# Last pass of a graph layer on one core: the normalised tile is split into f16 halves in SBUF and transposed by DMA

### Which function is being tuned?

```python
xn = layer_norm(x, ln_g, ln_b)
logits = jnp.einsum('bsd,de->bse', xn, Wg)
probs = jax.nn.softmax(logits, axis=-1)
top_p, top_i = jax.lax.top_k(probs, TOP_K)
conf = top_p / top_p.sum(-1, keepdims=True)
h = jax.nn.gelu(jnp.einsum('bsd,edh->bseh', xn, W1) + b1)
o = jnp.einsum('bseh,ehd->bsed', h, W2) + b2
sel = jnp.take_along_axis(o, top_i[..., None], axis=2)
combined = jnp.einsum('bskd,bsk->bsd', sel, conf)
return layer_norm(x + combined, out_g, out_b)
```

### Which lines change?

The 4 TensorE transposes of x2 and their PSUM bank are gone. ScalarE now reads x1 a second time and writes the normalised tile's high f16 half to SBUF, VectorE subtracts it from x2 in SBUF for the low half, and one DMA transposes both halves (128 rows of 1,024 f16 values) into `xT`. The halves are made, and the DMA is issued, two tiles ahead of the first layer, with two buffers of each. The freed bank is a second one for the logits. The best two are now read before the gelu. All the lists but the loads' offsets are put into another order: attention comes ahead of the first layer on TensorE, norm1 near the front on ScalarE, the norm's factors ahead of the offset on GpSimd, where the power of the first factor is computed by itself ahead of that of the second.

```diff
-        xT_hi = a.sb("c_xT_hi", [P, R, D], F16)
-        xT_lo = a.sb("c_xT_lo", [P, R, D], F16)
+        x16 = keep.g[:].rearrange("p a n -> p (a n)").bitcast(F16).rearrange("p (b h n) -> p b h n", b=R, h=2)
+        a.at += TO_32_BYTES
+        xT = a.sb("c_xT", [P, R, 2, D], F16)
...
-        ps_x = m.ps("cp_x", [P, D])
-        ps_z = m.ps("cp_z", [P, D])
+        ps_z = m.ps("cp_z", [P, R, D])
...
+                def transpose(t):
+                    b = t.slot(R)
+                    sp.wait_ge(sem["x_lo_ok"], t.n + 1)
+                    stand_alone(sp)
+                    if t.base >= R:
+                        sp.wait_ge(sem["z_ps"], t.n + 1 - R)
+                    stand_alone(sp)
+                    sp.dma_start_transpose(xT[:, b].rearrange("p a (k n) -> p (a k) n", k=KD),
+                                           x16[:, b].rearrange("p a n -> p (a n)")).then_inc(xT_in[b], 16)
...
-                over_tiles(sp, X, [(9, load), (-10, store)])
+                over_tiles(sp, X, [(9, load), (2, transpose), (-10, store)])
...
-                def x2_transposes(t):
-                    pe.wait_ge(sem["x2_ok"], t.n + 1)
-                    if t.base >= 1:
-                        pe.wait_ge(sem["xT_lo_ok"], t.n)
-                    for k in range(KD):
-                        last = nc.tensor.transpose(ps_x[:, k * P:(k + 1) * P],
-                                                   x2[:, t.slot(X), k * P:(k + 1) * P], keep.ident[:])
-                    last.then_inc(sem["xT_ps"], 1)
-
                 def first_layer(t):
                     b = t.slot(R)
-                    pe.wait_ge(sem["xT_lo_ok"], t.n + 1)
-                    if t.base >= 1:
-                        pe.wait_ge(sem["best_at_ok"], t.n)
-                    nc.tensor.matmul(ps_z[:, 0:ZC], f.ones[:], f.zb16[:], start=True, stop=False)
+                    if t.base >= R:
+                        pe.wait_ge(sem["gelu_ok"], t.n + 1 - R)
+                    nc.tensor.matmul(ps_z[:, b, 0:ZC], f.ones[:], f.zb16[:], start=True, stop=False)
+                    pe.wait_ge(xT_in[b], 16 * (t.uses(R) + 1))
                     for k in range(KD):
-                        for n, (xs, ws) in enumerate(((xT_hi, f.w1_hi), (xT_lo, f.w1_hi), (xT_hi, f.w1_lo))):
-                            last = nc.tensor.matmul(ps_z[:, 0:ZC], xs[:, b, k * P:(k + 1) * P], ws[:, k, :],
+                        for n, (half_of_x, ws) in enumerate(((0, f.w1_hi), (1, f.w1_hi), (0, f.w1_lo))):
+                            last = nc.tensor.matmul(ps_z[:, b, 0:ZC], xT[:, b, half_of_x, k * P:(k + 1) * P], ws[:, k, :],
                                                     start=False, stop=(k == KD - 1 and n == 2))
                     last.then_inc(sem["z_ps"], 1)
...
-                over_tiles(pe, X, [(-5, h_transposes), (0, first_layer), (1, x2_transposes), (-5, second_layer),
-                                   (7, attention)])
+                over_tiles(pe, X, [(-5, h_transposes), (7, attention), (0, first_layer), (-5, second_layer)])
...
                 def low_x2(t):
                     b = t.slot(R)
-                    dve.wait_ge(sem["xT_hi_ok"], t.n + 1)
-                    nc.vector.tensor_tensor(xT_lo[:, b, :], ps_x[:], xT_hi[:, b, :], ALU.subtract
-                                            ).then_inc(sem["xT_lo_ok"], 1)
+                    dve.wait_ge(sem["x2_ok"], t.n + 1)
+                    dve.wait_ge(sem["x_hi_ok"], t.n + 1)
+                    nc.vector.tensor_tensor(x16[:, b, 1, :], x2[:, t.slot(X), :], x16[:, b, 0, :], ALU.subtract
+                                            ).then_inc(sem["x_lo_ok"], 1)
 
                 def best_two(t):
                     q = t.slot(X)
-                    dve.wait_ge(sem["gelu_ok"], t.n + 1)
+                    dve.wait_ge(sem["z_ps"], t.n + 1)
                     stand_alone(dve)
-                    nc.vector.max(best[:, q, :], ps_z[:, HC:ZC]).then_inc(sem["best_ok"], 1)
+                    nc.vector.max(best[:, q, :], ps_z[:, t.slot(R), HC:ZC]).then_inc(sem["best_ok"], 1)
...
                 over_tiles(dve, X, [(-10, gain), (-5, low_h), (-10, finish), (6, add_attention), (0, best_two),
-                                    (1, low_x2), (0, best_places), (-5, add_experts),
-                                    (0, pick)])
+                                    (0, best_places), (0, pick), (2, low_x2), (-5, add_experts)])
...
                 def high_x2(t):
-                    b = t.slot(R)
-                    act.wait_ge(sem["xT_ps"], t.n + 1)
+                    b, q, g = t.slot(R), t.slot(X), t.slot(X) // G
                     if t.base >= R:
-                        act.wait_ge(sem["z_ps"], t.n + 1 - R)
-                    nc.scalar.activation(xT_hi[:, b, :], ps_x[:], ACT.Copy).then_inc(sem["xT_hi_ok"], 1)
+                        act.wait_ge(xT_in[b], 16 * t.uses(R))
+                    nc.scalar.activation(x16[:, b, 0, :], x1[:, q, :], ACT.Identity, bias=shift1[:, q:q + 1],
+                                         scale=rs1[:, g, 0, q % G:q % G + 1]).then_inc(sem["x_hi_ok"], 1)
 
                 def gelu(t):
-                    act.wait_ge(sem["z_ps"], t.n + 1)
+                    act.wait_ge(sem["best_at_ok"], t.n + 1)
                     if t.base >= H:
                         act.wait_ge(sem["hT_ps"], t.n + 1 - H)
-                    nc.scalar.activation(hb[:, t.slot(H), :], ps_z[:, 0:HC], ACT.Gelu_apprx_tanh,
+                    nc.scalar.activation(hb[:, t.slot(H), :], ps_z[:, t.slot(R), 0:HC], ACT.Gelu_apprx_tanh,
...
-                over_tiles(act, X, [(-5, high_h), (-6, square2), (0, gelu), (1, high_x2), (6, square1), (0, tanh),
-                                    (2, norm1)])
+                over_tiles(act, X, [(-5, high_h), (-6, square2), (2, norm1), (2, high_x2), (6, square1), (0, gelu),
+                                    (0, tanh)])
...
+                    nc.gpsimd.tensor_scalar(down1[:], of_group(sum1, t), -1.0 / D, None, ALU.mult
+                                            ).then_inc(sem["base1_ok"], 1)
+                    pool.wait_ge(sem["base1_ok"], g * 3 + 2)
+                    nc.gpsimd.tensor_tensor(rs1[:, at, 0, :], base1[:, 0, :], f.powers[:, 0, :], ALU.pow
+                                            ).then_inc(sem["rs1_ok"], 1)
+                    pool.wait_ge(sem["rs1_ok"], g * 2 + 1)
+                    nc.gpsimd.tensor_tensor(of_group(shift1, t), down1[:], rs1[:, at, 0, :], ALU.mult
+                                            ).then_inc(sem["shift1_ok"], 1)
+                    stand_alone(pool)
                     nc.gpsimd.tensor_scalar(base1[:, 1, :], of_group(ssq1, t), 1.0 / D ** 3, EPS,
                                             ALU.mult, ALU.add).then_inc(sem["base1_ok"], 1)
-                    nc.gpsimd.tensor_scalar(down1[:], of_group(sum1, t), -1.0 / D, None, ALU.mult
-                                            ).then_inc(sem["base1_ok"], 1)
                     pool.wait_ge(sem["base1_ok"], g * 3 + 3)
-                    nc.gpsimd.tensor_tensor(rs1[:, at], base1[:], f.powers[:], ALU.pow).then_inc(sem["rs1_ok"], 1)
-                    pool.wait_ge(sem["rs1_ok"], g + 1)
-                    nc.gpsimd.tensor_tensor(of_group(shift1, t), down1[:], rs1[:, at, 0, :], ALU.mult
-                                            ).then_inc(sem["shift1_ok"], 1)
+                    nc.gpsimd.tensor_tensor(rs1[:, at, 1, :], base1[:, 1, :], f.powers[:, 1, :], ALU.pow
+                                            ).then_inc(sem["rs1_ok"], 1)
+                    pool.wait_ge(sem["rs1_ok"], g * 2 + 2)
...
-                    pool.wait_ge(sem["x2_ok"], t.n + 1)
+                    pool.wait_ge(sem["x_hi_ok"], t.n + 1)
...
-                over_tiles(pool, X, [(-4, weigh), (-6, rstd2), (0, offset), (0, shares), (6, rstd1)])
+                over_tiles(pool, X, [(-4, weigh), (-6, rstd2), (6, rstd1), (0, offset), (0, shares)])
```

More of the change, by code:

```diff
@@ L60 @@
 WEIGHTS_AT = 36 * QC
+TO_32_BYTES = 4
 class Tile:
@@ L1627, in third_pass @@
         out_done = m.sems("c_out", R)
+        xT_in = m.sems("c_xT_in", R)
         names = ("a_ps", "x1_ok", "ssq1_ok", "base1_ok", "rs1_ok", "shift1_ok", "ratio_ok", "o_scale_ok",
-                 "x2_ok", "xT_ps", "xT_hi_ok", "xT_lo_ok", "z_ps", "gelu_ok", "best_ok", "best_at_ok",
+                 "x2_ok", "x_hi_ok", "x_lo_ok", "z_ps", "gelu_ok", "best_ok", "best_at_ok",
                  "gap_ok", "shared_ok", "tanh_ok", "share_ok", "picked_ok", "conf_ok", "hconf_ok", "conf_hi_ok",
@@ L1762, in best_places @@
                     stand_alone(dve)
-                    nc.vector.max_index(best_at[:, q, :], best[:, q, :], ps_z[:, HC:ZC]
+                    nc.vector.max_index(best_at[:, q, :], best[:, q, :], ps_z[:, t.slot(R), HC:ZC]
                                         ).then_inc(sem["best_at_ok"], 1)
```

### What did one profiled run look like?

One profiled execution on the slowest core, in us unless ns is written; L12 is line 12 of the kernel. 1 busy time (PEld: TensorE's weight loads), 2 busy tenths in 40 slices (PEclk: granted clock), 3 DMA queues, 4 the chain that ended last, 5 costly groups with the idle time before them and its releaser, 6 DMA issues. The chain is left out here.

```text
span 1070.7 us, 22122 instructions
## 1 busy us (share of the span) xinstructions
PE 993.3 (93%) x5589; PEld 545.5 (51%) x5589; DVE 810.0 (76%) x2130; ACT 722.2 (67%) x1603; POOL 579.1 (54%) x1062
## 2 busy tenths in 40 slices
PE   4899999999999999959998977999999999999983
PEld 3344444444444444424444443666666666666651
DVE  5677777777777777755555574579999998989886
ACT  4877777777777777635554534777777777777752
POOL 4444444333433343324444422778878888888793
PEclk9899999999999999989999988999999999999998
DMA  4599889888788888848888853223333333333112
GB/s 157 141 253 240 243 243 242 246 244 243 242 244 245 244 244 240 220 149 242 238 235 222 205 152 120 60 80 114 105 109 110 101 107 108 110 106 105 66 59 90
DMA packets 180740, 185.29 MB, mean 173 GB/s; under 512 B 101093, under 2 KB 103870, under 8 KB 180408
## 3 DMA queue, kind: packets, MB, share of 16 engines
q1 hardware_dynamic: 175092, 173.83, 54.8%
q0 software_dynamic: 5120, 10.50, 4.6%
q10 hardware_dynamic: 452, 0.10, 0.0%
HBM read 75.05 MB, written 88.51 MB: 153 GB/s over the span
## 5 line engine op out<-in xcount | busy, mean ns | idle before, releaser
L804 PE MATMUL ap_h<-w_hi,a_xT 128*128 128x512 f16 x632 | 190.9, 384 | 11.5 <-DVE w_lo L589 7.6
L818 PE MATMUL ap_qk<-w_hi,a_xT 128*128 128x512 f16 x632 | 188.3, 380 | 0.0
L386 POOL TENSOR_TENSOR a_q<-a_q,a_total 128x256 f32<-128x256 f32 x79 | 54.6, 691 | 134.9 <-DVE a_total L508 134.8
L804 PE MATMUL ap_h<-w_lo,a_xT 128*128 128x512 f16 x316 | 121.5, 385 | 0.0
L818 PE MATMUL ap_qk<-w_lo,a_xT 128*128 128x512 f16 x316 | 119.8, 379 | 0.0
L1697 PE MATMUL cp_z<-k_logits 128*128 128x264 f16 x948 | 119.5, 276 | 0.0
L1728 PE MATMUL cp_o<-k_logits 128*128 128x512 f16 x474 | 115.2, 379 | 0.0
L1676 PE MATMUL cp_a<-k_logits,qT_hi 128*128 128x512 f16 x316 | 107.4, 384 | 2.3 <-PEq L1029 2.3
L1970 POOL TENSOR_TENSOR k_logits<-k_logits 128x512 f32<-128x512 f32 x79 | 108.4, 1373 | 1.6 <-ACT c_x L1817 1.5
L804 PEld LDWEIGHTS ap_h<-w_hi,a_xT 128*128 128x128 f16 x632 | 62.0, 99 | 87.9 <-DMA a_xT<-a_x 13.0
L1697 PEld LDWEIGHTS cp_z<-k_logits 128*128 128x128 f16 x948 | 92.7, 98 | 13.5
(11 more groups left out here) (306 smaller groups left out, 2518.5 us busy)
## 6 DMA issues: line engine op xcount, KB each, us to landing
a_x<-in_x SPq DMA_DIRECT2D x78, 256.0 KB, 2.9
x_table<-a_x SPq DMA_DIRECT2D x78, 256.0 KB, 2.1
y_table<-a_x SPq DMA_DIRECT2D x78, 256.0 KB, 2.0
c_y<-y_table SPq DMA_DIRECT2D x78, 256.0 KB, 2.7
out_x<-k_logits SPq DMA_DIRECT2D x78, 256.0 KB, 2.0
c_y<-x_table SPq DMA_DIRECT2D x40, 256.0 KB, 4.7
h_table<-a_h SPq DMA_DIRECT2D x39, 256.0 KB, 2.0
h_table<-g SPq DMA_DIRECT2D x39, 256.0 KB, 2.0
```

The lines of the kernel that those rows point to most:

```text
L386: nc.gpsimd.tensor_tensor(heads(qb[:, q, :]), heads(qb[:, q, :]), total[:, t.slot(R), :].unsqueeze(2).to_broadcast([P, HEADS, SLICE]), ALU ...
L804: last = nc.tensor.matmul(ps_h[:, b, :], xT[:, b, half, k * P:(k + 1) * P], ws[:, k, D:2 * D], start=(k == 0 and n == 0), stop=(k == KD - ...
L818: last = nc.tensor.matmul(ps_qk[:, b, :], xT[:, b, half, k * P:(k + 1) * P], ws[:, k, 0:D], start=(k == 0 and n == 0), stop=(k == KD - 1 a ...
```

### What were the times without the change?

| what | us |
|---|---|
| time before, median of 3 runs | 1076.12 (1072.78 to 1077.95) |
| the profiled execution's own time | 1072.41 |
| its span | 1070.7 |
| TensorE busy in the span | 993.3 |
| VectorE busy | 810.0 |
| ScalarE busy | 722.2 |
| GpSimd busy | 579.1 |
| first matmul of the last pass starts at | 647.40 |
| chain that ended last: TensorE first layer (L1697), second layer (L1728), attention (L1676) | 9% of the span each |
| same chain: transposes of x2 (L1685) | 3% of the span |

### What was predicted before the run?

VectorE was to bound the last pass at 4.65 us a tile instead of TensorE's 4.92: 0.27 us for 79 tiles is 21 us, 18 net, so 1076 - 18 = 1058 us, 8 times in 10 between 1040 and 1074.

### What happened to the run time?

The kernel now needs 4.6% more time.

The changed kernel takes 1123.2 us (median of 4 runs, 1120.69 to 1128.64) against 1074.45 us for the kernel before (the three runs above and a fourth): a ratio of 1.0459, with a 95% interval of 1.0429 to 1.0489. It is slower by 48.8 us.

A forecast was written before the change was run, and what follows sets the result against it.

The forecast's parts named there:

- TensorE's floor falls to about 4.48 us: Middle of the last pass: without the four transposes, 0.44 us a tile, TensorE's chain falls from 4.92 to about 4.48 us.
- should stay hidden: The DMA replacing the transposes lands in 3.3 us, issued over one round ahead, with DMA engines 33% busy: no waits expected.
- ScalarE's second pass over x1 and the reordering stay below that.: Last pass: ScalarE's added work and the reordered lists were to stay below VectorE's 4.65 us a tile.
- the few microseconds that the sum leaves off: Deduction for the first tile's wait on a DMA and waits the reordered lists don't fill: 21 us becomes 18 net.
- makes VectorE 4.65 us, about the new period: VectorE's 4.45 us a tile plus 0.2 for the low half, overlapping GpSimd for part of the tiles, sets the period.
- the 21 us of the sum: Gain over the last pass before deductions: 4.92 - 4.65 = 0.27 us a tile for 79 tiles.
- If the low half doubles in most tiles: Strongest counter-case: low half grows some 0.75 us, VectorE needs 5.2 us a tile, kernel about 1098 us; slower: chance 0.09.

### Why was the prediction wrong?

The prediction was 1058 us; 1123.2 us was measured, outside the range and on the other side. The main cause: TensorE's rounds became shorter and were reordered, GpSimd's steps ahead of its weighing of h became longer, and GpSimd, which works strictly in order, could no longer finish the weighing in time. Once in four tiles TensorE stood still for about 3 us (39.8 us in the 300 us from 700 to 1000, none before), and behind 5 of these 13 stalls a round took 1.7 us more at a clock that fell to half. With the weighing alone moved ahead in GpSimd's list, the same work took 1087.7 us: 35.5 of the 48.8 us lost came back. The other 13 us lie mainly with VectorE, which has little slack left: TensorE then waited 20.7 us in 300 for VectorE's low half of h, and with the low half of x2 cut to 32 of 512 columns as well, the kernel took 1065.6 us, 22 us less again (more than 13, as that leaves out work that the kernel before does too).

Point by point:

- **"TensorE's floor falls to about 4.48 us", as the transposes go.** Right. Rounds without a stall are 4.49 us apart in the trace (788.71 to 793.20 us).
- **The DMA that replaces the transposes "should stay hidden".** Right: it landed in 3.1 us, and the first layer waited 1.3 us for it in the whole pass.
- **"ScalarE's second pass over x1 and the reordering stay below that."** For ScalarE that was right: it was busy for 3.85 us a tile. The reordering is the step that failed. It was priced at a part of the few microseconds that the sum leaves off, with only the engines' busy shares behind it: GpSimd at 81 of 100 us. The h transposes alone waited 54.9 us for GpSimd in the pass. The order of GpSimd's list sets when one result is ready, and there the kernel before had 0.56 us to spare in a group of four tiles. The change took 0.9 us through shorter rounds and 1.3 us by putting the attention ahead of the first layer, and made GpSimd's stretch 1.4 us longer: 3.0 us too late. With the attention put back behind the second layer the kernel took 1101.1 us. With GpSimd's old list and single power put back, and all else as changed, it took 1121.8 us: the stalls shrank to 30.7 us in 300, but TensorE's wait for the low half of h grew from 2.4 to 11.9 us, and ScalarE waited 42.7 us for a factor. The lists seem to hang together.
- **The low half's lengthening "makes VectorE 4.65 us, about the new period".** Its busy time was near that, 4.61 us a tile once the weighing was moved ahead and the stall was gone. But busy time isn't a period: with the gaps at its steps the tile took about 5.00 us, over the 4.92 us of before. So with the stall gone the change still lost 13 us, and the 21 us of the sum did not come.
- **"If the low half doubles in most tiles" (the way to the other side).** The meeting with GpSimd came, but mostly to GpSimd's cost. The low half took 0.76 us on average, not 1.4. GpSimd's work grew from 4.01 to 4.51 us a tile; with the low half cut to 32 columns it was 4.24. The second power makes 0.1 us of the growth (0.4 us in four tiles). The Trainium skill's page "SBUF — State Buffer", section "🔬 SBUF: two separate sides", calls the pair of ports that these two engines share "an exclusive lock, not a bandwidth split", where the one that starts first holds it. The timelines here agree as to who loses: an offset begun 0.04 us behind a low half took 1.77 instead of 1.26 us while the low half kept its 0.67, and in the kernel before a gain step begun 0.18 us behind an offset took 1.63 instead of 0.77 us. They got longer by 0.51 and 0.86 us, less than the 0.63 and 1.09 us for which the first was still running.

What stays open: how the 13 us split between VectorE's gaps and its meetings with GpSimd, as no run took away one without the other; and how much of the lateness in the changed kernel comes from the longer norm alone.

### What carries over to other kernels?

Before you shorten the round of the engine that sets the pace, look for results that other engines deliver once in a few rounds, and read from the timeline how long before their use they are ready: a kernel whose limiting engine is 100% busy can have such a result ready only 0.56 us ahead of its use. An engine's busy share says nothing of that when it works through a list in order; add up the steps that stand ahead of the result. And when an engine that is 90% busy is to become the next limit, forecast its period with its gaps, not its busy time.

### What did the runs show of the hardware?

A stall of 2.87 us was followed by about 4 us at a granted clock down to 0.50, which made attention and first layer 4.43 instead of 2.75 us: more than half of the stall once more. But of the 13 stalls from 700 to 1000 us only 5, of 2.84 to 3.68 us, had such a fall behind them; behind the other 8, of 2.50 to 3.63 us, the clock stayed at 1.00. With the attention put back behind the second layer it fell behind 3 of 14 stalls, which lasted 2.36 to 2.50 us. In these runs the length of a stall does not tell by itself whether the clock falls.

VectorE's subtraction with both inputs in SBUF lengthened 8 of the 9 GpSimd offsets that began while it ran; with one input in PSUM it lengthened none of 30.

GpSimd's power took 1.67 us for 8 columns and 1.04 us for 4, so that two halves cost 0.4 us more than the whole.
